# Biases of the attention layers added on GpSimd, and head sums inverted chunk by chunk, in a four-layer graph network

## Chip, cores, metric

The kernel runs on one core of a Trainium2 chip. The metric is the device time of one execution in microseconds (us), as a median of runs.

## What is computed

A graph of 3125 nodes of 128 features and 53125 edges (sorted by target node) goes through four layers, each with a residual and a layer norm:

```python
x = _layernorm(x + _L0_gnn_ref(x, W, b, src, dst, edge_weight))  # segment_sum of (x@W)[src]*w, + b
x = _layernorm(x + _L1_gnn_ref(...))                             # attention with 8 heads, then feed-forward
x = _layernorm(x + _L2_gnn_ref(...))                             # two GAT layers with pair norm
x = _layernorm(x + _L3_gnn_ref(...))                             # attention with 8 heads
```

The parts that the change touches are these lines of layer 1 (layer 3 has the first of them alone, with its own `Wo` and `bo`):

```python
head_out = jnp.where(zb > 0, wV / jnp.where(zb > 0, zb, 1.0), wV)
a = head_out.reshape(n, D) @ Wo + bo
hh = layer_norm(h + a, g1, b1)
ff = jax.nn.relu(hh @ W1 + c1) @ W2 + c2
return layer_norm(hh + ff, g2, b2)
```

`wV` is the sum over the edges of a node of the values times the scores, and `z` the sum of the scores.

## The kernel before

Nodes lie in 25 blocks of 128, cut into seven chunks (`CHUNKS`): six of four blocks and one of one. Edges lie in 416 tiles of 128, four to a group, 104 groups. The program is a row of phases, the same on every engine; each engine has its own list of instructions in the order in which its block of the program is written, and semaphores join them. Between the phases stand no barriers.

- `send`: the messages of layer 0 are made per source, and GpSimd adds them with indirect DMAs into four tables in DRAM (`agg_table`). SP loads the sources, and in the middle of its first groups (`load_rest`) nodes and all weights (`weight_loads`, L424).
- Layer 0's end: tables are summed, multiplied with `W0`, a row product adds the bias (`add_row`, L1428: a one-partition product of `ones` with the bias row), then the layer norm, and the tables of keys, values and queries (`tables`, L1466) are stored to DRAM.
- `attention(0)`: for every group GpSimd gathers key and value rows (L548), SP loads windows of queries, TensorE spreads them with one-hot matrices, DVE makes products and messages, and adds (L899) into `acc`, which holds for all nodes the weighted values (`acc[:, 0]`) and the score sums (`acc[:, 1]`).
- The attention's tail: `divide_by_sums`. TensorE transposes all 25 blocks of score sums to one column per head (L1474, `sel8`), DVE takes the maximum with 1e-30 (L1172) and the reciprocal (L1174) of all 200 columns, ACT spreads them over 16 features each (`spread_rden`, L722), then chunk by chunk TensorE brings them back to features by nodes (L1483), DVE multiplies `acc` (L1180), TensorE multiplies with `Wo` (L1489) and adds the bias with a row product (L1428), DVE adds the own `x` and takes the statistics (`layernorm`: L1129, L1105, L1109, L1115, L1117), and ACT normalises (L713). `staggered` writes these stages shifted by one chunk each into every engine's list.
- The feed-forward of layer 1: the normalised nodes are transposed (L1453) and scaled with `g1`, `b1` by ACT (L779) into `xT`; `feed_up` multiplies with `W1` (L1516), ACT takes the relu (L787), `feed_down` adds four products in PSUM for each block: `xT` with the identity (L1525), two halves with `W2` (L1527) and the row product of `c2` (L1428). DVE takes statistics from PSUM and ends two layer norms (`transformer_norms`, L1217, L1224). GpSimd adds `b2` to `xN` (L599) once the last chunk has been read.
- Two GAT layers (`gat`), with indirect gathers on GpSimd (L584), and a pair norm after each.
- The layer norm of layer 2, the tables of layer 3 (`biased_tables`), `attention(1)` and its tail, whose chunks SP stores to the output (L507).

The tail's lists come from these lines:

```python
staggered(divide_by_sums(0), residual(n_ln[1], project(Wo[0], row_bo[0]), n_nm[0].scaled), None, None, transposed(...))   # TensorE
staggered(divide_by_sums(0), None, layernorm(n_ln[1], nA))                                                              # DVE
spread_rden(0)                                                                                                          # ACT
staggered(normalise(n_ln[1], nA), None, None, affine_transposed)
```

`nodebuf` is one buffer of four parts of 3200 columns: `acc` takes the first two, `xT` the third and `nA` the fourth. During an edge pass of the attention `xT` and `nA` are not used.

## Time and profile before

| what | value |
|---|---|
| median of three runs | 3531.86 us (3525.09 to 3538.29) |
| profiled execution | 3523.55 us, its span 3521.6 us |
| busy: TensorE / DVE / ACT / GpSimd | 2408.0 / 1871.7 / 1663.6 / 2299.9 us |
| granted TensorE clock, mean | 0.797 |
| DMA, mean over the span | 128 GB/s |

The profile is of one execution. "Busy" is the time in which an engine worked on an instruction; waits are not in it. The granted clock is a share of TensorE's full speed. The phases follow one another at about: send 0 to 838 us, layer 0's end to 918, attention 923 to 1462, its tail and the feed-forward to 1597, tables to 1620, GAT layers 1624 to 2214 and 2255 to 2852, layer 2's norm and tables to 2908, attention 2913 to 3453, its tail to the end.

### The profile page before, as it was taken

What the parts mean: (1) busy time and instruction counts of PE and PEld (TensorE: products, weight loads), DVE (VectorE), ACT (ScalarE), POOL (GpSimd) and SP (SyncE); (2) the same over time, 40 slices, a digit from 0 to 9 for tenths busy, and PEclk for the clock granted to TensorE, in tenths of its full rate; (3) what the DMA queues carried; (4) which work ended last, traced back from release to release, by engine and by line L of the source; (5) the groups of instructions that cost most, each with busy time, mean ns of one, the idle gap of its engine ahead of it and who ended that gap; (6) DMA issues with size and microseconds to landing.
All of it is one profiled execution on the core that took longest, in us unless ns stands there. A gap on an engine that the chain in (4) does not pass through costs nothing.

```text
span 3521.6 us, 60019 instructions
## 1 busy us (share of the span) xinstructions
PE 2408.0 (68%) x13958; PEld 2077.8 (59%) x13958; DVE 1871.7 (53%) x5490; ACT 1663.6 (47%) x3850; POOL 2299.9 (65%) x2115
## 2 busy tenths in 40 slices
PE   3656666664777777785678777467777766777777
PEld 3555555554566666663567666356666645666666
DVE  2222222222467776543566667246766665777763
ACT  2332232231456665333465666346566555665652
POOL 4888888884477777304777773277777507777770
PEclk8565555556899999777887887778888778999996
DMA  8666666664455555205666662466666315555551
GB/s 223 108 106 106 103 104 107 104 91 92 141 155 157 154 158 154 71 0 136 163 154 150 160 157 64 109 161 155 154 155 156 94 38 164 156 158 154 158 150 31
DMA packets 555984, 449.88 MB, mean 128 GB/s; under 512 B 106504, under 2 KB 474678, under 8 KB 555318
## 3 DMA queue, kind: packets, MB, share of 16 engines
q0 software_dynamic: 126464, 191.83, 26.8%
q1 hardware_dynamic: 429366, 256.33, 26.7%
q8 instruction: 57, 0.93, 0.1%
q14 instruction: 97, 0.79, 0.1%
HBM read 395.04 MB, written 52.38 MB: 127 GB/s over the span
## 4 chain that ended last, share of the span: by engine, by line
POOL 23%; issue 11%; PE 8%; DVE 6%; DMA 5%; ACT 1%; DVEq 0%; SPq 0%; POOLq 0%; ACTq 0%
POOL nodebuf L584 13%; POOL rowbuf L548 6%; POOL rowbuf L584 4%; DMA nodebuf<-xs_table,src_idx 2%; PE psA L1346 2%; DMA rowbuf<-kv_table,idx 1%; PE psA L1350 1%; PE psQ L1358 1%; DVE nodebuf L1007 1%; DMA xd_table<-rowbuf 1%; PE psQ L1466 1%; DVE nodebuf L899 1%; DVE msg L990 1%; DVE msg L952 1%; PE psA L1428 0%
## 5 line engine op out<-in xcount | busy, mean ns | idle before, releaser
L548 POOL DMA_INDIRECT rowbuf<-kv_table,idx x832 | 805.5, 968 | 325.0 <-issue 235.6
L584 POOL DMA_INDIRECT nodebuf<-xs_table,src_idx x608 | 592.2, 974 | 376.4 <-DMA xd_table<-rowbuf 191.7
L561 POOL DMA_INDIRECT agg_table<-rowbuf,place x416 | 658.2, 1582 | 170.0 <-issue 120.7
L1268 PE MATMUL psQ<-winbuf,hotT 128*128 128x128 f32 x2496 | 422.2, 321 | 298.6 <-ACT hotT L629 245.9
L1268 PEld LDWEIGHTS psQ<-winbuf,hotT 128*128 128x128 f32 x2496 | 363.8, 224 | 380.6 <-issue 324.0
L629 ACT COPY hotT<-psT 128x512 f32<-128x512 f32 x312 | 182.5, 585 | 832.3 <-PE psT L1258 819.3
L613 ACT ACTIVATE hot<-iota,dst_rel 128x128 f32<-128x128 f32 x1664 | 525.5, 387 | 12.7 <-PE psQ L1358 12.5
L1286 PE MATMUL psA<-hot,msg 128*128 128x128 f32 x1664 | 356.5, 298 | 114.2 <-DVE msg L952 109.8
L899 DVE TENSOR_TENSOR nodebuf<-nodebuf,psA 128x256 f32 x832 | 349.0, 419 | 53.9 <-issue 3.8
L1346 PE MATMUL psA<-nodebuf,ident 128*128 128x260 f32 x608 | 213.6, 485 | 222.9 <-DMA nodebuf<-xs_table,src_idx 220.8
L1286 PEld LDWEIGHTS psA<-hot,msg 128*128 128x128 f32 x1664 | 265.0, 200 | 152.8 <-DVE nodebuf L899 104.1
L1298 PE MATMUL psA<-msg,score 128*128 128x128 f32 x832 | 206.0, 426 | 198.2 <-issue 136.3
L1288 PE MATMUL psA<-hot,score 128*128 128x128 f32 x1664 | 337.3, 286 | 0.0
L970 DVE SCALAR_TENSOR_TENSOR leaky<-psA,att 128x512 f32<-128x512 f32 x208 | 143.5, 690 | 313.9 <-PE psA L1350 303.2
L1298 PEld LDWEIGHTS psA<-msg,score 128*128 128x128 f32 x832 | 179.0, 317 | 221.6 <-issue 221.5
L620 ACT ACTIVATE hot<-hot,ones 128x512 f32<-128x512 f32 x416 | 297.6, 715 | 7.9
L1350 PEld LDWEIGHTS psA<-winbuf,hotT 128*128 128x128 f32 x1664 | 284.0, 240 | 21.7
L920 DVE TENSOR_TENSOR place<-off,src_f 128x4 int32<-128x4 f32 x104 | 17.2, 165 | 515.2 <-DMA agg_table<-rowbuf,place 514.2
L1358 PE MATMUL psQ<-hot,msg 128*128 128x128 f32 x1664 | 271.8, 316 | 20.1 <-DVE msg L990 11.4
L930 DVE TENSOR_TENSOR prod<-rowbuf,psQ 128x512 f32<-128x512 f32 x208 | 143.0, 688 | 258.5 <-DMA rowbuf<-kv_table,idx 256.9
L1346 PEld LDWEIGHTS psA<-nodebuf,ident 128*128 128x128 f32 x608 | 128.7, 235 | 257.1 <-issue 167.4
L1350 PE MATMUL psA<-winbuf,hotT 128*128 128x130 f32 x1664 | 280.2, 324 | 0.0
(227 smaller groups left out, 4218.0 us busy)
## 6 DMA issues: line engine op xcount, KB each, us to landing
winbuf<-xd_table SPq DMA_DIRECT2D x832, 65.0 KB
winbuf<-q_table SPq DMA_DIRECT2D x832, 64.0 KB
nodebuf<-in_src SPq DMA_DIRECT2D x104, 256.0 KB, 3.7
winbuf<-in_x SPq DMA_DIRECT2D x416, 64.0 KB
prod<-rel_table SPq DMA_DIRECT2D x104, 256.0 KB
score<-rel_table SPq DMA_DIRECT2D x104, 256.0 KB
rowbuf<-kv_table,idx POOLq DMA_INDIRECT x832
nodebuf<-xs_table,src_idx POOLq DMA_INDIRECT x608
```

The lines of the kernel that those rows point to most:

```text
L548: pool.indirect_dma_start(out=rows[s][:, k * width:(k + 1) * width], out_offset=None, in_=table, in_offset=bass.IndirectOffsetOnAxis(ap=id ...
L561: pool.indirect_dma_start(out=agg_table[k], out_offset=bass.IndirectOffsetOnAxis(ap=place[s][:, k:k + 1], axis=0), in_=rows[s][:, k * D:(k ...
L584: pool.indirect_dma_start(out=slot[:, k, :], out_offset=None, in_=xs_table[n][:, :], in_offset=bass.IndirectOffsetOnAxis(ap=src_idx[:, G * ...
L613: last = nc.scalar.activation(hot[s][:, k, :], iota[:, :], ACT.Square, bias=rel(i, s, k), scale=-1.0)
L899: V.tensor_tensor(d, d, psS[s % 2][:, k], ALU.add).then_inc(ns.acc_written.sem, 1)
L1268: last = mm(psQ[par][:, k * D:(k + 1) * D], hotT[par][:, k, :], window[s][:, k, :], start=True, stop=True)
L1286: last = mm(psS[par][:, k, 0, :], messages(s, k), hot[s][:, k, :], start=True, stop=True)
L1288: last = mm(psS[par][:, k, 1, :], weights(par, k), hot[s][:, k, :], start=True, stop=True)
L1298: last = mm(psA[par][:, k * D:(k + 1) * D], matched[par][:, k, :], msg[par][:, k, :], start=True, stop=True)
L1346: mm(psZ[par][:, k:k + 2, 0:GW], ident[:, :], ring[g % RING][:, k:k + 2, :], start=True, stop=False)
L1350: last = mm(psZ[par][:, k, 0:GW], hotT[par][:, k, :], wide_window[s][:, k, :], start=False, stop=k % 2 == 1)
L1358: last = mm(psQ[m % 2][:, k * P:(k + 1) * P], msg[m % 2][:, k, :], hot[m % SLOTS][:, k, :], start=True, stop=True)
```

## The change

- The bias rows `row_bo` and `row_c2` are gone. `bo` of both layers, `c2`, `g1` and `b1` are now loaded as 128 equal rows each (`bc_bo`, `bc_c2`, `bc_g1`, `bc_b1`).
- `own_with_bias` on GpSimd writes `x + bo` for all 25 blocks into the part of `nodebuf` that `xT` has (`own`), after the last product of the attention's tables and ahead of its gathers. The layer norm adds `own` instead of `xN`.
- The feed-forward's residual with its two biases, `nA * g1 + (b1 + c2)`, is made by GpSimd per chunk (`fed_of`) in the second part of `nodebuf` (`fed`). TensorE's identity and row products of `feed_down` are gone; DVE adds `fed` to the two `W2` products and writes the sum to `nA`, from which the statistics and the scaling now read.
- `b2` is added to `xN` right after the last gather, as the layer norm no longer reads `xN`.
- `head_sums` makes the maximum and the reciprocal per chunk (in the second halves of `psA`), as one more stage of `staggered` on TensorE and DVE; `spread_rden` is a stage on ACT.

```diff
+            (bc_bo[0][:, :], row("L1_gnn_bo").to_broadcast([P, D])), (bc_bo[1][:, :], row("L3_gnn_bo").to_broadcast([P, D])),
+            (bc_c2[:, :], row("L1_gnn_c2").to_broadcast([P, D])),
+            (bc_g1[:, :], row("L1_gnn_g1").to_broadcast([P, D])), (bc_b1[:, :], row("L1_gnn_b1").to_broadcast([P, D])),
...
+            def own_with_bias(n, ln, t):
+                pool.wait_ge(s_wts, 16 * len(weight_loads))
+                pool.wait_ge(n_ln[ln].norm_ready.sem, n_ln[ln].norm_ready.base + len(CHUNKS))
+                pool.wait_ge(n_tb[t].product_ready.sem, n_tb[t].product_ready.base + NB)
+                nc.gpsimd.tensor_tensor(own, xN[:, :, :], bc_bo[n][:, :].unsqueeze(1).to_broadcast([P, NB, D]),
+                                        ALU.add).then_inc(n_nm[n].own_ready.sem, 1)
+
             zero_acc(n_ln[0].z_ready, len(CHUNKS))
+            own_with_bias(0, 0, 0)
+            nc.gpsimd.tensor_tensor(bc_b1[:, :], bc_b1[:, :], bc_c2[:, :], ALU.add).then_inc(s_b1, 1)
             attention(0, 0)
-            for c, (b0, nb) in enumerate(CHUNKS):
-                if c == 0:
-                    pool.wait_ge(n_ln[1].added.sem, n_ln[1].added.base + len(CHUNKS))
...
+            def fed_of(c):
+                b0, nb = CHUNKS[c]
+                pool.wait_ge(n_ln[1].norm_ready.sem, n_ln[1].norm_ready.base + c + 1)
+                nc.gpsimd.tensor_tensor(fed[:, b0:b0 + nb, :], nA[:, b0:b0 + nb, :],
+                                        bc_g1[:, :].unsqueeze(1).to_broadcast([P, nb, D]), ALU.mult).then_inc(n_ff.gained.sem, 1)
+                pool.wait_ge(n_ff.gained.sem, n_ff.gained.base + c + 1)
+                nc.gpsimd.tensor_tensor(fed[:, b0:b0 + nb, :], fed[:, b0:b0 + nb, :],
+                                        bc_b1[:, :].unsqueeze(1).to_broadcast([P, nb, D]), ALU.add).then_inc(n_ff.fed_ready.sem, 1)
...
@@ scalar
-            staggered(normalise(n_ln[1], nA), None, None, affine_transposed)
+            staggered(spread_rden(0), None, None, normalise(n_ln[1], nA), None, None, affine_transposed)
...
@@ vector
+            def head_sums(n):
+                ns = n_nm[n]
+
+                def stage(c):
+                    b0, nb = CHUNKS[c]
+                    at = slice(b0 * HEADS, (b0 + nb) * HEADS)
+                    dve.wait_ge(ns.den_ready.sem, ns.den_ready.base + c + 1)
+                    V.tensor_scalar(den[:, at], up_psum[c % 2][:, 0:nb * HEADS], 1e-30, None, ALU.max).then_inc(ns.den_copied.sem, 1)
+                    dve.wait_ge(ns.den_copied.sem, ns.den_copied.base + c + 1)
+                    V.reciprocal(rden[:, at], den[:, at]).then_inc(ns.rden_ready.sem, 1)
+                return stage
...
-            staggered(divide_by_sums(0), None, layernorm(n_ln[1], nA))
+            staggered(head_sums(0), divide_by_sums(0), None, layernorm(n_ln[1], nA, own, n_nm[0].own_ready))
...
-                block_stats(n_ff.z_ready, c + 1, z, st, m, nb, n_ff.stats_ready, n_ff.var_ready)
+                dve.wait_ge(n_ff.z_ready.sem, n_ff.z_ready.base + c + 1)
+                dve.wait_ge(n_ff.fed_ready.sem, n_ff.fed_ready.base + c + 1)
+                V.tensor_tensor(z, zchunk(c)[:, 0:nb, :], fed[:, b0:b0 + nb, :], ALU.add).then_inc(n_ff.added.sem, 1)
+                block_stats(n_ff.added, c + 1, z, st, m, nb, n_ff.stats_ready, n_ff.var_ready)
...
@@ tensor
+                    for j in range(nb):
+                        last = mm(up_psum[c % 2][:, j * HEADS:(j + 1) * HEADS], acc[:, 1, (b0 + j) * P:(b0 + j + 1) * P], sel8[:, :],
+                                  start=True, stop=True)
+                    last.then_inc(ns.den_ready.sem, 1)
...
-                    mm(z, acc[:, 0, b * P:(b + 1) * P], w[:, :], start=True, stop=False)
-                    return add_row(z, bias[0:1, :])
+                return lambda z, b: mm(z, acc[:, 0, b * P:(b + 1) * P], w[:, :], start=True, stop=True)
...
-                reached(pe, n_ff.scaled, c - 1)
+                reached(pe, n_ff.added, c - 1)
                 for j in range(nb):
-                    z = zchunk(c)[:, j, :]
-                    mm(z, xT[:, (b0 + j) * P:(b0 + j + 1) * P], ident[:, :], start=True, stop=False)
                     for k in range(2):
-                        mm(z, ffT[c % 2][:, k, j * P:(j + 1) * P], W2[:, k, :], start=False, stop=False)
-                    last = add_row(z, row_c2[0:1, :])
+                        last = mm(zchunk(c)[:, j, :], ffT[c % 2][:, k, j * P:(j + 1) * P], W2[:, k, :], start=k == 0, stop=k == 1)
```

The list of TensorE after the last group of the second attention, before:

```order
L1474 MATMUL psT<-sel,nodebuf 128x8 x25
L1483 MATMUL psQ<-ident,nodebuf 128x128 x8
L1489 MATMUL psA<-Wo,nodebuf 128x128
L1428 MATMUL psA<-row_bo,ones 128x128
L1489 MATMUL psA<-Wo,nodebuf 128x128
L1428 MATMUL psA<-row_bo,ones 128x128
L1489 MATMUL psA<-Wo,nodebuf 128x128
L1428 MATMUL psA<-row_bo,ones 128x128
```

and with the change (L1519 are the sums, L1533 the divide products, L1538 the `Wo` products):

```order
L1519 MATMUL psA<-sel,nodebuf 128x8 x8
L1533 MATMUL psQ<-ident,nodebuf 128x128 x4
L1519 MATMUL psA<-sel,nodebuf 128x8 x4
L1533 MATMUL psQ<-ident,nodebuf 128x128 x4
L1538 MATMUL psA<-Wo,nodebuf 128x128 x4
L1519 MATMUL psA<-sel,nodebuf 128x8 x4
L1533 MATMUL psQ<-ident,nodebuf 128x128 x4
```

The 25 sum products stand in portions of four between the chunks, and no row product is left among the `Wo` products.

The list of GpSimd between the send pass and the first attention, before (L538 and L540 make constants, L561 is the send pass, L591 the clearing of `acc`, L548 the gathers):

```order
L538 AFFINE_SELECT upto<-upto 128x128
L540 AFFINE_SELECT sel<-sel 128x8
L561 DMA agg_table<-rowbuf,place 3328x128 x416
L591 MEMSET nodebuf 128x6400
L548 DMA rowbuf<-kv_table,idx 128x256 x16
```

and with the change (L604 is `own_with_bias`, L609 the sum of `b1` and `c2`):

```order
L545 AFFINE_SELECT upto<-upto 128x128
L547 AFFINE_SELECT sel<-sel 128x8
L568 DMA agg_table<-rowbuf,place 3328x128 x416
L598 MEMSET nodebuf 128x6400
L604 TENSOR_TENSOR nodebuf<-xN,bc_bo 128x3200
L609 TENSOR_TENSOR bc_b<-bc_b,bc_c 128x128
L555 DMA rowbuf<-kv_table,idx 128x256 x16
```

The two new adds stand ahead of the first gather; those of the second attention have the one of L604 at the same place.

## Rows read from the trace of the kernel before

**Rows 1.** Stretches: from:to, length, busy us and count of each engine, TensorE clock, DMA.
```profile
...
1462.00:1625.00 163.00, 129.01 (x528) 94.70 (x528) 64.30 (x274) 50.30 (x114) 8.31 (x8) 0.72 0.09 22
1625.00:2214.00 589.00, 418.52 (x2380) 369.62 (x2380) 370.47 (x1035) 333.51 (x752) 402.99 (x416) 0.82 0.56 141
...
3453.00:3521.60 68.60, 56.60 (x200) 45.22 (x200) 20.32 (x82) 16.49 (x40) 0.00 (x0) 0.51 0.08 24
...
```

**Rows 2.** Waits of GpSimd in the second attention, 2913 to 3453 us: total, times, longest.
```profile
POOL rowbuf L548 <- issue: 118.0, 387, 0.3
POOL rowbuf L548 <- DVE msg L952: 8.5, 28, 0.3
```

**Rows 3.** Timeline of TensorE, last stretch: start, us, what, out<-in, count, idle before.
```profile
3475.09 2.08 PE L1483 MATMUL psQ<-ident,nodebuf 128*128 128x128 f32 x8
...
3477.52 0.79 PE L1428 MATMUL psA<-row_bo,ones 1*128 1x128 f32 x2
...
3478.96 0.79 PE L1428 MATMUL psA<-row_bo,ones 1*128 1x128 f32 x2
...
3482.58 0.58 PE L1483 MATMUL psQ<-ident,nodebuf 128*128 128x128 f32 x1
```

**Rows 4.** Groups by form, 3453 to 3521.6 us: count, busy us, mean ns, idle before, releaser.
```profile
L1129 DVE TENSOR_TENSOR xN<-psA,xN 128x512 f32<-128x512 f32 x6 | 4.1, 690 | 20.6 <-PE psA L1428 20.6
```

**Rows 5.** Timeline of TensorE at the start of the last stretch.
```profile
3453.64 9.70 PE L1474 MATMUL psT<-sel,nodebuf 128*128 128x8 f32 x50 [2.33 <-DVE nodebuf L899]
3465.89 0.58 PE L1483 MATMUL psQ<-ident,nodebuf 128*128 128x128 f32 x1 [2.54 <-ACT nodebuf L722]
```

**Rows 6.** Timelines of DVE and of TensorE in the feed-forward.
```profile
1546.12 0.89 DVE L1105 BATCH_NORM_STATS2 stats<-psA 128x6 f32<-128x128 f32 x4 [13.62 <-PE psA L1428]
...
1548.91 0.49 PE L1525 MATMUL psA<-ident,nodebuf 128*128 128x128 f32 x2
1549.24 0.61 PE L1527 MATMUL psA<-W,winbuf 128*128 128x128 f32 x4
1549.78 0.48 PE L1428 MATMUL psA<-row_c,ones 1*128 1x128 f32 x2
1550.19 0.38 PE L1525 MATMUL psA<-ident,nodebuf 128*128 128x128 f32 x1
...
1552.11 0.16 DVE L1117 SCALAR_TENSOR_TENSOR shift<-mv,rstd 128x4 f32<-128x4 f32 x1
...
1592.25 0.29 DVE L1105 BATCH_NORM_STATS2 stats<-psA 128x6 f32<-128x128 f32 x1
```

**Rows 7.** Timelines of TensorE and GpSimd at the start of both attentions.
```profile
912.20 5.63 PE L1466 MATMUL psQ<-Wkvq,nodebuf 128*128 128x384 f32 x14 [0.30 <-ACT rowbuf L735]
...
923.23 1.02 POOL L548 DMA_INDIRECT rowbuf<-kv_table,idx  x1 [27.90 <-DMA idx<-src_idx]
...
2901.78 5.80 PE L1466 MATMUL psQ<-Wkvq,nodebuf 128*128 128x384 f32 x14 [0.26 <-DVE rowbuf L1165]
...
2912.78 0.96 POOL L548 DMA_INDIRECT rowbuf<-kv_table,idx  x1 [44.13 <-DMA idx<-src_idx]
```

**Rows 8.** GpSimd's line 599 (ns min/median/max, first and last start), a row of DVE's timeline.
```profile
L599 POOL TENSOR_TENSOR xN<-xN,bc_b x7: 459/1263/1270, 1526.3 to 1533.7; 128x512 f32<-128x512 f32 x6, 128x128 f32<-128x128 f32 x1
...
1531.66 0.84 DVE L1117 SCALAR_TENSOR_TENSOR shift<-mv,rstd 128x1 f32<-128x1 f32 x1
```

**Rows 9.** Timelines of SP and GpSimd in the send pass, and its stretch 40:60.
```profile
51.60 0.35 SPq L424 DMA_DIRECT2D bc_kvq<-in_L_gnn_bk  x1
...
52.47 0.43 SPq L424 DMA_DIRECT2D bc_kvq<-in_L_gnn_bq  x1
...
72.61 1.55 POOL L561 DMA_INDIRECT agg_table<-rowbuf,place  x1 [11.43 <-DVE place L920]
...
40.00:60.00 20.00, 0.78 (x8) 0.54 (x6) 0.00 (x0) 2.10 (x6) 15.14 (x11) 0.63 0.93 199
```

**Rows 10.** A stretch of the feed-forward, columns as in rows 1.
```profile
1545.00:1552.00 7.00, 7.00 (x40) 5.08 (x39) 4.96 (x26) 0.59 (x2) 0.00 (x0) 1.00 0.00 0
```

67 lines of the change are left out of this document (38 added, 29 removed).

## The prediction

> **What bounds the kernel now.** I read the stretches first [rows 1]. Five edge passes fill most of the span. During them GpSimd issues indirect DMAs most of the time: 402.99 us of the 589 us of the first GAT layer are busy, and the issues have 0.3 us between them. In the attention passes it never stops at all: in 540 us its only waits are the 0.3 us between two issues [rows 2]. The change touches no instruction of an edge pass, but it does touch what stands before one and what stands behind one. Behind the first attention lie 163 us and behind the second 68.6 us in which GpSimd and DMA do next to nothing and TensorE is busy most of the time (129.01 and 56.60 us), DVE little (64.30 and 20.32 us) [rows 1]. There the time is TensorE's. The steady chunk of the last stretch shows it [rows 3]: from one divide product (L1483) to the next 7.49 us pass, without a gap on TensorE. From one row product (L1428) to the next 1.44 us pass, which is a row product and a Wo product. Four such pairs are 5.76 us; the four divide products get the remaining 1.73 us, 0.43 us each, though they have the same 128x128 shape. DVE waits for it: before the six adds of this stretch (L1129, 690 ns each) it sat idle 20.6 us, all until a row product [rows 4].
>
> **Row products of the two attention layers.** Removed are 25 in each. Without them the Wo products stand back to back like the divide products, so I price them at 0.43 us. That is the nearest row: same shape, same engine state. A block falls from 1.44 to 0.43 us: 1.01 x 25 = 25.3 us a layer. Bounds: if a Wo product kept half of its pair's time, 18 us a layer; at the most 28 us. The end of the stretch is TensorE's in the new form too: a chunk needs 1.55 (sums), 1.73 (divide) and 1.73 us (Wo), 5.0 us, while DVE's 20.32 us over 6.25 chunks are 3.3 us a chunk, to which the chunkwise maximum and inversion add some 0.4.
>
> **Sums chunk by chunk.** The 50 passes of L1474 take 9.7 us on TensorE before anything else may go, and then TensorE waits 2.54 us until DVE has inverted all 200 sums and ACT has spread the first [rows 5]. The same passes remain, 8 of 50 per chunk (1.55 us), so what goes is only the wait of 2.54 us. The first chunks have gaps of their own (sums, DVE, ACT, divide, DVE, Wo, one after the other). Replaying the three queues with these durations gives 1 us of gain a layer; I keep 0 to 3. In sum 26.5 us for each layer.
>
> **Feed-forward.** Removed per block: the identity product (L1525) and the row product (L1428) [rows 6]. From one L1525 to the next are 1.28 us, 5.1 us a chunk; two W2 products alone take 0.54 us (from L1527 to L1428), 2.2 us a chunk. But DVE's chunk is 6.2 us long already (from the first statistics at 1546.12 to the last coefficient, L1117 at 1552.11), with some 0.7 us for copying the transpose, and it gains an add of 0.69 us: 7.6 us. The first six chunks now take (1592.25 - 1546.12)/6 = 7.69 us each [rows 6]. So only 0.1 us a chunk goes, under 1 us in all, and **DVE takes over as the bound**. What is won in full is the first chunk, whose products nothing hides: 2.9 us. In sum 3.5 us (bounds: 0, and 10 if the copies hide).
>
> The two adds of a chunk on GpSimd (1.26 us each, [rows 8]) run while the layer norm still has 5 us a chunk, and are over before the first feed-forward product is; the b2 adds move ahead, behind the last gather. The sum of b1 and c2 is one small op. All this is free as long as GpSimd has nothing else there, which [rows 1] shows (8 of 163 us busy).
>
> **What is added ahead of the gathers.** GpSimd must now write x + bias over 128x3200 after the last table product and before its first gather. No row has this size. A 128x512 add of GpSimd takes 1.263 us and a 128x128 one, the last of seven, 0.459 [rows 8]: by the slope 2.1 ns an element, 6.9 us; by the longer op alone 7.9. I take 6.9. The last table product ends at 917.8 and 2907.6, the first gather went at 923.23 and 2912.78 [rows 7]. Now it goes at 917.8 + 6.9 + 0.4 (b1 + c2) + 0.3 = 925.4 and 2907.6 + 6.9 + 0.3 = 2914.8. Since the gathers then run without a pause, this is passed on in full: +2.2 and +2.0 us (bounds 2 and 8 together).
>
> **Start.** The loads stand in SP's list ahead of the next source loads. Two broadcast loads take 0.87 us there, 0.44 each [rows 9]. Two loads more are +0.9 us, and if a row load costs nothing the three that become broadcasts make it 2.2. They also move 5 x 64 KB = 0.33 MB more; at the 199 GB/s of that stretch 1.7 us. GpSimd waits there 11.43 us for what these loads hold back [rows 9], and once it runs the send pass has no slack to catch up. Between 0.9 and 3.9 us; I take 2.
>
> **Waits of DVE on GpSimd.** The coefficient op of one value took 0.84 us instead of 0.16 [rows 6, 8]: it started at 1531.66, while seven GpSimd adds ran back to back, starting from 1526.3 to 1533.7, 1.23 us apart; the fifth of them ends when it ends, at 1532.50. The Trainium skill, SBUF — State Buffer, Who interferes with whom, says that a DVE instruction with two SBUF inputs and a GpSimd instruction that reads SBUF exclude one another for a whole instruction. The row fits. It speaks against this change: GpSimd adds now stand beside the last message products of the first attention and beside seven coefficient ops. One stall is up to 1.26 us, so 0 to 10 us for eight; most lie where TensorE is the bound, and I take 1.
>
> **Sum.** -26.5 - 26.5 - 3.5 + 4.2 + 2 + 1 = -49.3. The profiled execution took 3523.55 us (span 3521.6), giving 3474.3 for one like it. It lies 8.3 us below the median of the three runs shown, 3531.86, whose own spread is 13 us. The forecast for a median is 3531.86 - 49.3 = **3482.6**. About 0.5% (18 us) is what a measurement of this kernel can tell from no change.
>
> **Rivals.**
> A, TensorE's clock rises in the two tails. It is granted at 0.51 in the last stretch [rows 1], close to the lower of its two levels (1.2 of 2.4 GHz), though TensorE has next to no gap there; the feed-forward behind the first tail has 1.00 [rows 10]. With the row products gone, the wide products stand dense for 3.4 of every 5 us. At the faster level the chunk is DVE's, some 4 us: 5.5 and 8.5 us more are won, 3468. Against: narrow sum products now stand in every chunk, and the 0.51 of before was granted with such products in the stretch.
> B, the clock falls in the feed-forward. There TensorE's work drops from 5.1 + 1.7 us a chunk to half of 7.6. At 0.50 it would need about 8 us a chunk, transposes included, and the chain through ACT gets longer: 10 us by the replay, 3492.6. The Trainium skill, TensorE: Matmul & The Clock Gate, Part 1, What's actually happening, has the throttled state as the default that activity releases, which is the case for B; the trace has 1.00 here so far [rows 10]. For the forecast: wide 128x512 products of feed-up remain.
> C, the hops become the bound of the tails: sums, maximum, inversion, spreading on ACT, divide, multiply, Wo pass from engine to engine each chunk. ACT's spreading stands behind a normalisation of 1.65 us. If a chunk takes 6.5 instead of 5.0 us, 2 x 6.25 x 1.5 = 19 us are lost: 3501.4. Against: two chunks are in flight on each buffer pair.
> D, the GpSimd add in front of the gathers is far dearer than its slope says, for instance by 15 us each: +30 us, 3513 to 3520, about no change.
> E, slower: with less to do TensorE enters the first GAT layer at the low clock and stays there. It is busy 418.5 of 589 us at 0.82 [rows 1]; at 0.50 the same work needs 686 us, +97 us, 3580. It decides below a grant of 0.58, where its work fills the stretch. Against it: the clock was low already at the end of the tail before, and the GAT layer has its own dense products.
> That the change does not do what it says: the order of the instructions shows the products gone, so I leave 1%, inside D's time.
>
> **Numbers.** Forecast 0.60, A 0.14, B 0.12, C 0.07, D 0.05, E 0.02. The range reaches over A (3468 less 4 for the unknown prices) and B (3492 plus 4): 3464 to 3496, leaving out C, D, E. Faster by over 0.5% (under 3514) is the forecast, A, B and C and a part of D: 0.95; within it 0.03 (the rest of D); slower 0.02.
>
> **What would show it.** Right: no L1428-like product but those of layer 0 in TensorE's rows; 5.0 us from divide to divide product in the last stretch, and its length 42 us instead of 68.6; a GpSimd op of about 6.9 us ahead of each attention pass and first gathers 2 us later against the last table product; feed-forward chunks of 7.6 us ended by DVE. Wrong: a granted clock other than 0.50 in the tails or 1.00 in the feed-forward (A, B), TensorE idle between sums and divide in every chunk (C), a GpSimd op over 10 us (D), a GAT layer longer than 600 us (E).

## The result and the profile after

The changed kernel takes 3493.78 us, median of 4 runs (3481.61 to 3499.89), beside 3533.1 us for the kernel before in the same measurement: a ratio of 0.9895, 95% interval 0.9873 to 0.9917, or 39 us less. The forecast had 3482.6 and 49 us less, a ratio of 0.986, which lies outside the interval. The direction was right, and the gain comes from where the forecast had it; about a fifth of it is missing. Two later measurements of the unchanged pair gave 0.9872 (0.9849 to 0.9895; 3484.19 beside 3528.17) and 0.9880 (0.9861 to 0.9900; 3493.92 beside 3533.11), so the gain is 39 to 44 us.

The page of the profiled execution (span 3498.1 us), its busy times and, from the groups by form, what GpSimd now computes:

```profile
PE 2320.5 (66%) x13758; PEld 2015.9 (58%) x13758; DVE 1884.9 (54%) x5521; ACT 1669.5 (48%) x3850; POOL 2356.4 (67%) x2132
...
L604 POOL TENSOR_TENSOR nodebuf<-xN,bc_bo 128x3200 f32<-128x3200 f32 x2 | 13.9, 6930 | 63.8 <-PE psQ L1506 63.8
...
L616 POOL TENSOR_TENSOR nodebuf<-nodebuf,bc_g 128x512 f32<-128x512 f32 x6 | 7.6, 1270 | 31.4 <-ACT nodebuf L739 31.4
```

The own add takes 6.93 us (forecast 6.9). The stretches, columns as in [rows 1]: first attention, its tail with the feed-forward, first and second GAT layer with what follows, second attention, last tail, and then parts of that tail.

```profile
930.00:1488.00 558.00, 392.24 (x2908) 350.78 (x2908) 379.06 (x828) 318.35 (x718) 424.85 (x425) 0.96 0.53 147
1488.00:1617.00 129.00, 79.74 (x378) 59.89 (x378) 70.17 (x293) 50.80 (x114) 16.09 (x14) 0.77 0.11 28
...
3460.00:3498.10 38.10, 24.16 (x150) 23.40 (x150) 21.16 (x93) 16.80 (x40) 0.00 (x0) 0.72 0.14 43
3460.00:3470.00 10.00, 9.89 (x46) 9.89 (x47) 3.07 (x9) 1.85 (x3) 0.00 (x0) 0.50 0.00 0
3470.00:3476.00 6.00, 6.00 (x55) 6.00 (x55) 4.05 (x15) 2.20 (x3) 0.00 (x0) 0.98 0.00 0
3476.00:3480.00 4.00, 1.32 (x12) 1.23 (x12) 3.83 (x21) 2.35 (x6) 0.00 (x0) 1.00 0.04 13
```

The last stretch fell from 68.6 to 38 us, not to 42, because TensorE's granted clock no longer stays at 0.51: it is 0.50 for the first ten microseconds and then rises to 0.98. TensorE's timeline there (start, us, what) shows both levels and a new gap:

```profile
3460.11 3.58 PE L1519 MATMUL psA<-sel,nodebuf 128*128 128x8 f32 x16 [2.28 <-DVE nodebuf L926]
3463.55 2.06 PE L1533 MATMUL psQ<-ident,nodebuf 128*128 128x128 f32 x8
3465.40 1.71 PE L1519 MATMUL psA<-sel,nodebuf 128*128 128x8 f32 x8
3466.96 2.05 PE L1533 MATMUL psQ<-ident,nodebuf 128*128 128x128 f32 x8
3468.81 1.75 PE L1538 MATMUL psA<-Wo,nodebuf 128*128 128x128 f32 x8
3470.40 0.96 PE L1519 MATMUL psA<-sel,nodebuf 128*128 128x8 f32 x8
3471.21 1.14 PE L1533 MATMUL psQ<-ident,nodebuf 128*128 128x128 f32 x8
3472.19 1.06 PE L1538 MATMUL psA<-Wo,nodebuf 128*128 128x128 f32 x8
3473.08 0.96 PE L1519 MATMUL psA<-sel,nodebuf 128*128 128x8 f32 x8
3473.89 1.14 PE L1533 MATMUL psQ<-ident,nodebuf 128*128 128x128 f32 x8
...
3479.39 1.16 PE L1533 MATMUL psQ<-ident,nodebuf 128*128 128x128 f32 x8 [2.68 <-ACT nodebuf L750]
```

(Each product of this kernel is two records, so x8 are the four of a chunk.) At the low clock one round of sums, divide and `Wo` products takes 5.00 us (3465.40 to 3470.40), as the forecast had it, where the round of before, without the sums, took 7.49. At the high clock 2.68 us pass from one round of divide products to the next (3471.21 to 3473.89). Then TensorE waits 2.68 us for a spread by ACT: `L750` of the fifth chunk stands in ACT's list behind the normalisation of the first (3477.19 to 3478.84). DVE's part of that chunk had not been ready much earlier: the inversion that the spread reads (`L1206`) ran from 3477.29 to 3477.64. From there the chunk is DVE's and ACT's.

Where the whole time went shows only over several executions, since one differs from the next by several microseconds; the spans of those profiled differ by 35.6 us in the mean. I took four profiles of the kernel before and five of the changed one, and in each the same twelve marks. This table is worked out from the start times of those instructions (mean, smallest and largest, us):

```
stretch                                        before               after                diff  forecast
start .. last indirect DMA of the send pass    833.9                836.3                +2.5   +2
.. first gather of layer 1                      90.6 (90.0-91.1)     93.6 (92.3-95.0)    +3.0   +2.2
.. last of its 416 gathers                     529.7 (527.5-531.0)  535.8 (527.7-541.4)  +6.1    0
.. first head-sum product                       13.4 (13.0-13.8)     17.5 (17.0-17.9)    +4.1   +1
.. first GAT gather (tail and feed-forward)    163.5 (160.4-167.3)  128.5 (126.7-131.1) -35.0  -30
.. last gather of the first GAT layer            530.5 (529.0-531.3)  531.9 (531.3-532.8)  +1.4    0
.. first gather of the second GAT layer        102.1                102.0                -0.1    0
.. its last                                    531.0 (529.5-533.2)  533.2 (531.0-534.4)  +2.1    0
.. first gather of layer 3                     122.6 (121.6-123.8)  126.2 (125.9-126.4)  +3.5   +2.0
.. last of its 416 gathers                     528.7 (527.2-530.6)  533.8 (527.8-539.9)  +5.2    0
.. first head-sum product                       12.5 (11.7-13.2)     13.4 (13.1-13.7)    +0.9    0
.. end                                          68.0 (66.6-69.1)     38.7 (37.9-40.7)   -29.3  -26.5
sum                                                                                     -35.6  -49.3
```

The two stretches with the tails and the feed-forward gave more than forecast, 64.3 us instead of 56.5. Against this surplus of 7.8 us the rest is 21.5 us dearer than forecast: 0.5 at the start, 2.3 ahead of the gathers, 4.0 at the ends of the attention passes and 14.8 in the four gather passes. So the error of 10 us in the whole is small in part because two larger ones cancel.

The last three in order. First the end of the first attention pass. DVE's rows, then GpSimd's, in the profiled execution:

```profile
1472.16 0.98 DVE L926 TENSOR_TENSOR nodebuf<-nodebuf,psA 128x256 f32 x2
1473.06 8.13 DVE L979 TENSOR_TENSOR msg<-rowbuf,score 128x512 f32<-128x512 f32 x1
1481.11 0.67 DVE L957 TENSOR_TENSOR prod<-rowbuf,psQ 128x512 f32<-128x512 f32 x1
```
```profile
1472.31 0.95 POOL L555 DMA_INDIRECT rowbuf<-kv_table,idx  x1 [0.30 <-issue]
1473.28 8.21 POOL L622 TENSOR_TENSOR xN<-xN,bc_b 128x512 f32<-128x512 f32 x7
```

A message add (`L979`, two inputs in SBUF), which takes 0.68 us in the median, took 8.13: it began before the last gather was out and ended only in the last of the seven b2 adds that the change has moved right behind that gather (it ended at 1481.18, the train at 1481.50). TensorE's next product waited 8.14 us for it.

The second place is the time ahead of the gathers, with the own add as long as forecast and the gather right behind it:

```profile
923.38 6.94 POOL L604 TENSOR_TENSOR nodebuf<-xN,bc_bo 128x3200 f32<-128x3200 f32 x1 [24.20 <-PE psQ L1506]
930.28 0.45 POOL L609 TENSOR_TENSOR bc_b<-bc_b,bc_c 128x128 f32<-128x128 f32 x1
930.89 1.02 POOL L555 DMA_INDIRECT rowbuf<-kv_table,idx  x1 [0.16 <-issue]
```

The third is the four gather passes themselves, whose instructions did not change: 14.8 us, of which the attention passes have 11.3. Most of it is in every single gather. GpSimd's gathers of both attention passes, before and with the change (ns: smallest, median and largest):

```profile
L548 POOL DMA_INDIRECT rowbuf<-kv_table,idx x832: 944/946/1469, 923.2 to 3441.9; - x167
```
```profile
L555 POOL DMA_INDIRECT rowbuf<-kv_table,idx x832: 952/957/1477, 930.9 to 3446.7; - x167
```

The median gather takes 946 ns in all four profiles of before and 953 or 957 in the five of the changed kernel. In the GAT layers it is 945 and 952 to 955. Over the 1664 gathers of the four passes this is 11.5 us more in the mean, when each gather of over 1.05 us is counted with the mean of the others. The experiments below show which part of the change brings it.

The rest, 3.1 us in the mean and the larger part of the scatter, is in long gathers. Part of a gather's time depends on what DVE does beside it. The two rows of GpSimd and the row of DVE of one moment of the first pass:

```profile
1070.97 0.96 POOL L555 DMA_INDIRECT rowbuf<-kv_table,idx  x1 [0.30 <-issue]
1072.23 1.37 POOL L555 DMA_INDIRECT rowbuf<-kv_table,idx  x1 [0.30 <-issue]
```
```profile
1072.08 0.69 DVE L979 TENSOR_TENSOR msg<-rowbuf,score 128x512 f32<-128x512 f32 x1
```

The gather that starts while a message add runs takes 1.37 us instead of 0.96. In this pass 50 of the 416 gathers took over 1.05 us, and in 48 of these cases a message add was the DVE instruction beside them; in the first profile of the kernel before there were 23 long ones. A message add starts on average some 10.3 us after the first gather of its group, and two groups take 10.0 us in the median: small shifts decide whether it falls just ahead of a group's first gather or just behind.

### The profile page after: what moved, and what is told of

It reads as the page before. It is cut to its first block, busy times and chain, and to the rows that moved or that the text cites. A ratio compares the mean times of both kernels' runs of the same rounds, so it can differ in the third digit from the quotient of the medians.

```text
span 3498.1 us, 59674 instructions
## 1 busy us (share of the span) xinstructions
PE 2320.5 (66%) x13758; PEld 2015.9 (58%) x13758; DVE 1884.9 (54%) x5521; ACT 1669.5 (48%) x3850; POOL 2356.4 (67%) x2132
## 4 chain that ended last, share of the span: by engine, by line
POOL 25%; issue 12%; PE 7%; DVE 5%; DMA 4%; ACT 1%; DVEq 0%; POOLq 0%; SPq 0%
POOL nodebuf L591 11%; POOL rowbuf L555 9%; POOL rowbuf L591 5%; DMA nodebuf<-xs_table,src_idx 2%; PE psA L1386 2%; PE psA L1390 2%; PE psQ L1398 1%; DVE nodebuf L1034 1%; DMA xd_table<-rowbuf 1%; DVE msg L1017 1%; PE psQ L1506 1%; DMA rowbuf<-kv_table,idx 1%; DMA rowbuf<-xs_table,src_idx 0%; DVE stats L1132 0%; ACT xN L739 0%
## 5 line engine op out<-in xcount | busy, mean ns | idle before, releaser
L555 POOL DMA_INDIRECT rowbuf<-kv_table,idx x832 | 826.8, 994 | 253.3 <-issue 249.6
L591 POOL DMA_INDIRECT nodebuf<-xs_table,src_idx x608 | 593.1, 975 | 372.2 <-DMA xd_table<-rowbuf 187.4
```

Of the source, the lines that this page charges most:

```text
L555: pool.indirect_dma_start(out=rows[s][:, k * width:(k + 1) * width], out_offset=None, in_=table, in_offset=bass.IndirectOffsetOnAxis(ap=id ...
L591: pool.indirect_dma_start(out=slot[:, k, :], out_offset=None, in_=xs_table[n][:, :], in_offset=bass.IndirectOffsetOnAxis(ap=src_idx[:, G * ...
```

## The experiments

In all of them the stretches are those of the table; "before" and "changed" are its means. Times are compared only within one measurement, on one chip.

**The pair again.** No edit.

> The kernel before, unchanged, for a second profile of it. It tells how far two executions differ in the stretches that the comparison rests on. In the first profile the 416 gathers of an attention pass took 527.5 us (layer 1) and 529.2 us (layer 3) from the first start to the last; in the profile of the changed kernel 541.4 and 536.4 us. Theory 1 (a difference between executions): the second profile of before has passes that differ from the first by several us, and a median gather that may differ from 0.946 us. Theory 2 (the change causes it): both passes again within 1 us of 527.5 and 529.2, median gather 0.946.

> The changed kernel, unchanged, on the same chip as the other runs of this call. Time 0.987 to 0.992 of before. Theory 1 (difference between executions): gather passes of another length than 541.4 and 536.4 us, nearer to 530. Theory 2 (cause in the change): 541 and 536 again. Both: the last message add of DVE in the first attention pass takes some 8 us again, beside seven GpSimd adds; it is due to the order of the instructions and not to chance.

> The changed kernel once more, unchanged, for a third profile and beside the next runs. Its two profiles so far had 50 and 51 gathers of over 1.05 us in the first attention pass and took 541.4 and 540.3 us for it; the run with the b2 adds moved, whose instructions are the same up to the end of that pass, had 24 and took 530.9 us. Theory 1 (chance of the execution, nothing of the change): 528 to 542 us, not tied to 541. Theory 2 (this program falls into it each time): 540 to 542 us and about 50 long gathers.

> The kernel before, for one more profile. Theory 1 (chance): gather passes anywhere from 528 to 540 us. Theory 2 (the change lengthens them): 527 to 532 us.

> The changed kernel, for one more profile. Theory 1 (chance): gather passes anywhere from 528 to 540 us. Theory 2 (the change lengthens them): layer 1 at 536 to 542 us.

> As for the profile of before in this call: 528 to 540 by chance, 527 to 532 if the change is the cause.

> As for the profile of the changed kernel in this call: 528 to 540 by chance, layer 1 at 536 to 542 if the change is the cause.

Measured for the two attention passes: before 527.5 and 529.1, 531.0 and 530.6, 529.6 and 527.2, 530.8 and 527.7 us; changed 541.4 and 536.4, 540.3 and 527.8, 536.0 and 539.9, 527.7 and 531.6, 533.8 and 533.5 us. Neither theory holds as it was put; each has a part of it. The 541 is no property of the program, since one execution had 527.7: the changed kernel scatters over 14 us where the one before scatters over 4. In the first profile of each, message adds that began within the last microsecond ahead of a group's first gather were 71 of 104 in the first pass of the changed kernel and 29 in that of before, and over the nine executions the passes with more of them tend to be the longer ones (25 of 104 at 527.7 us). Why an execution falls into that phase more or less often isn't settled.

The median gather is another matter, and belongs to the program. It is 946 ns in all nine profiles of kernels that do not have the 128x3200 own add on GpSimd (the four of before, two of the kernels with one part only, and the three below with that add on DVE), and 953 to 957 in all nine of those that have it (the five of the changed kernel, both versions of the b2 adds, the own add made twice, and the kernel with no part but the row products). Put into the kernel before, the own add brings it; moved to DVE, it takes it away again, in the GAT passes too. In each profile this is 9 to 16 us over the four passes. Why a gather is longer behind such an add, and why two of the five profiles of the changed kernel have 957 and three 953, stays open.

**The b2 adds.** First moved behind the feed-forward input adds, then left in place with a wait between them:

```diff
-            for b0, nb in CHUNKS:
-                nc.gpsimd.tensor_tensor(xN[...], xN[...], bc_b2 ...).then_inc(n_ff.xb_ready.sem, 1)
             for c in range(len(CHUNKS)):
                 fed_of(c)
+            for b0, nb in CHUNKS:
+                nc.gpsimd.tensor_tensor(xN[...], xN[...], bc_b2 ...).then_inc(n_ff.xb_ready.sem, 1)
```
```diff
-            for b0, nb in CHUNKS:
+            for c, (b0, nb) in enumerate(CHUNKS):
+                if c:
+                    pool.wait_ge(n_ff.xb_ready.sem, n_ff.xb_ready.base + c)
```

> The changed kernel with the seven b2 adds of GpSimd behind the seven pairs of feed-forward input adds instead of right behind the last gather. Theory (GpSimd adds shut DVE out of its two-input ops): the message add of DVE behind the last gather takes 0.7 us instead of 8.13, the head sums start 13.3 us behind the last gather instead of 17.9, and the kernel gains 4.6 us (3 to 7), 0.13%. Rival (the end of the pass is bound by the last rows' arrival and TensorE, the long add is covered): the head sums start at the same distance of 17 to 18 us and nothing is gained. The b2 adds then stand at some 1530 us beside the first feed-forward ops of DVE, which may lose up to 1 us.

> The changed kernel with a wait of each b2 add of GpSimd for the one before it, so that the seven no longer stand back to back. Theory (a message add of DVE that meets a train of adds of GpSimd without waits gets its turn only when the train ends): the message add takes 0.7 to 2 us instead of 8.1, and the head sums start 13 to 14 us behind the last gather instead of 17.8. Rival (each add shuts DVE out and the next takes over at once, whatever the wait): 8 us again, 17.8.

Moved: the message add takes 0.7 us, and the head sums start 13.1 us behind the last gather, as they do before the change. The whole kernel gains nothing that shows: 3483.87 beside 3484.19, where 3 to 7 us less were expected. In its profile the next stretch is 131.2 us, where the changed kernel has 126.7 to 131.1; whether the 4.4 us are given back there or lost in the scatter is open. Its first pass, whose instructions are those of the changed kernel, took 530.9 us. With waits, DVE's rows at the same place:

```profile
1463.87 2.04 DVE L981 TENSOR_TENSOR msg<-rowbuf,score 128x512 f32<-128x512 f32 x1
...
1468.62 1.14 DVE L977 TENSOR_SCALAR clipped<-raw 128x32 f32<-128x32 f32 x1
1469.69 0.96 DVE L928 TENSOR_TENSOR nodebuf<-nodebuf,psA 128x256 f32 x2
1470.57 1.06 DVE L981 TENSOR_TENSOR msg<-rowbuf,score 128x512 f32<-128x512 f32 x1
```

2.04 us instead of 8.13, and the head sums 13.6 us behind the last gather. So the long add comes from the train without a gap, and a semaphore wait between its adds opens it. The whole time, 3489.18 beside 3493.92 us, isn't clear of noise: the ratio to the kernel before is 0.9880 (0.9859 to 0.9901) here and 0.9880 (0.9861 to 0.9900) without the waits.

**The own add.** On DVE behind the last table copy; on DVE with the b2 adds beside it; and twice on GpSimd:

```diff
-            own_with_bias(0, 0, 0)
-            nc.gpsimd.tensor_tensor(bc_b1[:, :], bc_b1[:, :], bc_c2[:, :], ALU.add).then_inc(s_b1, 1)
             attention(0, 0)
+            nc.gpsimd.tensor_tensor(bc_b1[:, :], bc_b1[:, :], bc_c2[:, :], ALU.add).then_inc(s_b1, 1)
...
             tables(0)
+            own_with_bias(0, 0, 0)
             dve.wait_ge(s_zeroed, 1)
```
```diff
             own_with_bias(0, 0, 0)
+            dve.wait_ge(n_nm[0].own_ready.sem, n_nm[0].own_ready.base + 1)
+            for b0, nb in CHUNKS:
+                V.tensor_tensor(xN[...], xN[...], bc_b2 ...).then_inc(n_ff.xb_ready.sem, 1)
```
```diff
+                nc.gpsimd.tensor_tensor(own, xN, bc_bo[n] ...).then_inc(n_nm[n].own_first.sem, 1)
+                pool.wait_ge(n_nm[n].own_first.sem, n_nm[n].own_first.base + 1)
                 nc.gpsimd.tensor_tensor(own, xN, bc_bo[n] ...).then_inc(n_nm[n].own_ready.sem, 1)
```

> The changed kernel with the add of x and the output bias (128x3200) on DVE, behind its last table copy, instead of on GpSimd ahead of the gathers. Theory: the add takes about 4.3 us on DVE (a 128x512 add takes 0.69), which waits there for the first gathered rows anyway, and the first gather goes 5.4 us behind the last table product, as before the change, instead of 7.5 us. The gain is 2.2 + 2.0 = 4.2 us, 0.12% (2 to 6). Rival: the first gather waits for what the table stores need, which has moved too (the DVE add stands in front of nothing there), and nothing is gained; or the pass starts its DVE work 4 us later and never catches up, +4 us a pass.

> The changed kernel with both the add of x and output bias and the seven b2 adds on DVE ahead of the first gathered rows, none of them on GpSimd. Against the run with only the first of them on DVE: head sums 13.1 us behind the last gather, where they stand already there by its profile, so nothing there; no GpSimd adds beside the feed-forward either. Theory: first gathers 2.5 us earlier than in the changed kernel in both layers, no message add of 8 us, feed-forward not disturbed: 5 to 10 us faster than the changed kernel, 0.980 to 0.985 of before. Rival: 8 us of DVE work ahead of the pass is more than the first rows leave it; the pass ends 4 us later, no gain over the changed kernel in layer 1.

> The changed kernel with the 128x3200 add of GpSimd ahead of each attention made twice, into the same place. Theory (work ahead of the gathers is passed on in full): first gathers 7.0 us later in each layer, 13 to 15 us in all, 0.4% slower than the changed kernel. Rival (the later start is made up in the pass): passes shorter by part of it, under 7 us in all.

On DVE: 3470.34 beside 3484.19 us for the changed kernel, 13.9 us instead of the 4.2 expected. The add takes 3.49 us there:

```profile
923.42 3.49 DVE L1234 TENSOR_TENSOR nodebuf<-xN,bc_bo 128x3200 f32<-128x3200 f32 x1 [0.73 <-DMA q_table<-rowbuf]
```

By its profile the first gathers come 3.0 and 1.8 us earlier, as expected. Another 4.5 us were not foreseen: the head sums start 13.0 us behind the last gather. The small sum of b1 and c2 now stands ahead of the b2 adds, with a wait behind it, and the message add at the last gather got its turn. A later one fell into the middle of the seven adds:

```profile
1464.79 0.68 DVE L971 TENSOR_TENSOR msg<-rowbuf,score 128x512 f32<-128x512 f32 x1
...
1470.59 0.75 DVE L971 TENSOR_TENSOR msg<-rowbuf,score 128x512 f32<-128x512 f32 x1
```
```profile
1464.98 0.80 POOL L603 TENSOR_TENSOR bc_b<-bc_b,bc_c 128x128 f32<-128x128 f32 x1
1465.86 8.26 POOL L615 TENSOR_TENSOR xN<-xN,bc_b 128x512 f32<-128x512 f32 x7
```

It took 0.75 us, though adds ran on GpSimd from 1465.86 to 1474.12; this time an add of GpSimd was held, the fifth, with 1.72 us instead of 1.27. What DVE meets in a train is thus not always the wait to its end: the add that was held through began ahead of the train's first add, this one in its middle. The other 4.6 us of the gain are what the gathers have less: with a median of 946 ns instead of 953 the four passes of this profile have 8.5 us less, counted as above, than the profile of the changed kernel beside it, and the scatter of the long ones takes part of it back. With the b2 adds on DVE too: 3471.9 us, ratio 0.9831 (0.9810 to 0.9853) against 0.9819 (0.9794 to 0.9844), no further gain. Twice on GpSimd: 3506.22 beside 3493.92 us, 12.3 us more, with ratios to before of 0.9911 (0.9886 to 0.9936) and 0.9880 (0.9861 to 0.9900), which just overlap. The trace is clearer: the first gathers come 6.4 and 7.1 us later, 13.5 in all, and its passes are not shorter than those of the changed kernel (536.0 and 538.7 us). Work ahead of the gathers is passed on nearly in full.

**The parts alone,** each put into the kernel before. Row products of the attention layers out; sums chunk by chunk; the feed-forward part:

```diff
-                    mm(z, acc[...], w[:, :], start=True, stop=False)
-                    return add_row(z, bias[0:1, :])
+            return lambda z, b: mm(z, acc[...], w[:, :], start=True, stop=True)
```
```diff
-            staggered(divide_by_sums(1), residual(n_ln[3], project(Wo[1], row_bo[1]), n_nm[1].scaled))
+            staggered(head_sums(1), divide_by_sums(1), residual(n_ln[3], project(Wo[1], row_bo[1]), n_nm[1].scaled))
```
```diff
-                    mm(z, xT[...], ident[:, :], start=True, stop=False)
                     for k in range(2):
-                        mm(z, ffT[...], W2[:, k, :], start=False, stop=False)
-                    last = add_row(z, row_c2[0:1, :])
+                        last = mm(zchunk(c)[:, j, :], ffT[...], W2[:, k, :], start=k == 0, stop=k == 1)
```

> The kernel before with one part of the change: the output bias of the two attention layers is added to x on GpSimd ahead of the gathers, and the 25 row products of each are gone. Sums of the weights at once, feed-forward as before. Theory 1 (the tails were TensorE's at the low clock): each tail is 25 us shorter, and 4 more where the clock rises in it; against that +3.1 and +2.6 us ahead of the gathers and 1 us at the start: 44 to 52 us less than before, 1.3 to 1.5%. The clock question: if the dense products alone lift the clock, the last stretch has a grant well over 0.50 here too; if it needs the chunkwise sums, it stays at 0.50 to 0.52. Rival (the row products were cheap, the sums' wait was dear): under 25 us.

> The kernel before with one part of the change: sums of the weights made, inverted and spread chunk by chunk. Row products stay. Theory 1 (as predicted): TensorE is busy all along either way, only the wait of 2.5 us at the front goes, partly: 0 to 3 us a layer, together 0.0 to 0.2%, clock 0.50 in the tails. Rival: the dense product train of the tail begins at once, the clock rises in it and the tail gets shorter by 10 us or more.

> The kernel before with one part of the change: feed-forward input with bias made on GpSimd, added on DVE; identity and row products of the feed-forward gone. The b2 adds stay at their old place, behind the last sum of the attention's tail. Theory (DVE bounds the chunk at 7.6 to 7.8 us either way): only the first chunk's products are won, 3 us, less 1.3 us for three broadcast loads at the start: 0 to 4 us, 0.0 to 0.1%. Rival 1 (TensorE falls to the low clock between its products and DVE waits for it): up to 10 us slower. Rival 2 (TensorE was the bound): 15 us and more faster.

Row products: 3491.66 beside 3526.79 us, ratio 0.9900 (0.9880 to 0.9920), 35 us. Sums: 3524.35, 0.9985 (0.9971 to 0.9999), 2.4 us. Feed-forward: 3521.56, 0.9987 (0.9971 to 1.0004), 5.2 us, not clear of nothing. Together 43 us, as much as the whole change. The first is less than the 44 to 52 us that I expected. In its profile the tails are 24 us shorter each and 3.9 us go ahead of the gathers, as the theory had it. What the theory had not is that the gathers have the median of 953 ns here: 9.4 us more over the four passes than in the mean of before, about what is missing from the 44. The last stretches of the three, in this order, whole and in a part:

```profile
3447.00:3490.10 43.10, 27.13 (x149) 26.27 (x149) 19.39 (x80) 16.50 (x40) 0.00 (x0) 0.66 0.13 38
...
3471.00:3483.00 12.00, 6.46 (x36) 5.89 (x36) 11.39 (x56) 8.15 (x23) 0.00 (x0) 0.86 0.28 83
```
```profile
3465.00:3530.80 65.80, 56.11 (x200) 44.71 (x200) 22.02 (x93) 16.79 (x40) 0.00 (x0) 0.52 0.08 25
...
3477.00:3489.00 12.00, 12.00 (x43) 9.53 (x43) 3.98 (x14) 2.20 (x3) 0.00 (x0) 0.50 0.00 0
```
```profile
3456.00:3511.40 55.40, 44.01 (x199) 35.94 (x199) 19.86 (x80) 16.50 (x40) 0.00 (x0) 0.65 0.10 29
...
3468.00:3480.00 12.00, 11.08 (x59) 9.15 (x60) 4.44 (x14) 4.99 (x9) 0.00 (x0) 0.84 0.00 0
```

Without row products the clock rises; with row products and chunkwise sums it stays at 0.50, though TensorE is busy all of 12 us. The third is a tail whose instructions are those of before: here the clock rose, to a mean of 0.84 in the 12 us shown and of 0.87 in the next 12, and the stretch lasted 55.8 us from the first head sum instead of 68.0. So the old form can have the high clock too. Over all profiles of this study the clock rose in each of the 24 tails without row products, for 10 us and more. Of the twelve tails with them it did so for 17 us in this one, for under 7 us in the two of the second profile of before, and in none of the other nine. The 24 us of the kernel without row products thus hold some gain by the clock beside that of the products; how much of each, the run doesn't tell apart.

**The start.** On top of the own add on DVE, all weight loads moved in SP's list:

```diff
             def load_rest():
...
-                for dst, src in weight_loads:
-                    sp.dma_start(dst, src).then_inc(s_wts, 16)
...
             turns(sp, fetch_sources, load_rest)
+            for dst, src in weight_loads:
+                sp.dma_start(dst, src).then_inc(s_wts, 16)
```

> The version with the own add on DVE, and all weight loads moved in SP's list from the start of the send pass to behind its last source loads. Theory (these loads hold back the source loads and with them GpSimd, which never catches up): SP issues for the weights for 16 us, from 45.6 to 61.5 us in the changed kernel; the idle time of GpSimd of 17 us there shrinks by 10 to 16, and the whole kernel by as much, 0.3 to 0.45%: 3455 to 3461 where the version with the loads early has 3470. It would show that the two added and three widened loads cost 0.4 to 0.5 us each on the path. Rival (the idle time is due to the loads of x, 7 us on SP ahead of them, or the late weights hold the sum stage back): nothing is gained, or lost up to 10 us.

3457.86 us, ratio 0.9781 (0.9759 to 0.9803): 36 us less than the changed kernel beside it, and 75 less than before. GpSimd in the changed kernel and in this one, at the same time:

```profile
56.76 1.55 POOL L568 DMA_INDIRECT agg_table<-rowbuf,place  x1 [0.30 <-issue]
75.45 1.55 POOL L568 DMA_INDIRECT agg_table<-rowbuf,place  x1 [17.14 <-issue]
```
```profile
57.25 1.55 POOL L568 DMA_INDIRECT agg_table<-rowbuf,place  x1 [0.30 <-issue]
59.10 1.55 POOL L568 DMA_INDIRECT agg_table<-rowbuf,place  x1 [0.30 <-issue]
```

The gap of 17 us is gone (it was 13.9 in the profile with the own add on DVE and the loads early), and the send pass ends at 822.5 us instead of 837.8 there; over all profiles with the loads early it ends between 832.1 and 837.8. Against the version with the own add on DVE alone, at 0.9819 of before, this is 13 us, within the 10 to 16 expected. It is the fastest version of the study, and it beats both kernels.

## Why the prediction was right or wrong

**What bounds the kernel.** Right. Between the passes TensorE held the end, and the price of the row products was right too: at the clock of 0.50 the round took the 5.00 us of the forecast, with 1.75 us for the four `Wo` products, 0.44 each against 0.43. That the run without row products alone shortens each tail by 24 us, against the 25.3 of the text, is in part luck, since the clock rose in it. The sums chunk by chunk gave 2.4 us for both layers; the sum had about 1 a layer.

**The clock in the tails.** The forecast kept 0.50 and had rival A with 0.14. What happened is A and C together. The clock rose after some ten microseconds in the last tail (0.98 from 3470 to 3476), the chunk fell to 2.68 us, and then the hops took over, with TensorE waiting 2.68 us for ACT's spread and DVE busy in 3.83 of the 4 us from 3476 to 3480. The two tails with the feed-forward gave 7.8 us more than forecast, under the 14 of A. The argument against A, that narrow sum products stand in every chunk, was wrong: they stand in the stretch with 0.98. The Trainium skill, TensorE: Matmul & The Clock Gate, Part 1, What's actually happening, has the throttled state as the default that activity releases. The traces here don't contradict it, but busy time alone doesn't tell the cases apart: with row products a stretch that was busy for all of 12 us had 0.50 (the second of the three profiles above), and in the changed kernel 9.89 busy of 10 us were followed by 0.98. Row products go with the low clock in most tails and not in all; that they are its cause isn't shown.

**Feed-forward.** DVE became the bound as forecast: 46.55 us for six chunks in the profiled execution (first statistics 1538.57, those of the last chunk 1585.12), 7.76 us each against the 7.6 of the text and 7.69 before. Rival B's clock came too, but cost little, since DVE had the chunk:

```profile
1538.00:1585.00 47.00, 25.38 (x124) 18.12 (x122) 37.37 (x173) 17.38 (x44) 0.00 (x0) 0.79 0.00 1
```

From the first statistics to the first GAT gather it is 78.5 us, 78.4 before, so in these two profiles the whole gain of that stage lies ahead of it. The 1.00 on which the text built was one state of the kernel before, though. From the first to the last `W2` product its four profiles took 46.9 and 47.0 us at a mean clock of 1.00, and 52.7 and 52.0 us at 0.84 and 0.89. The changed kernel took 44.5 to 45.1 us at 0.80 to 0.84. In the mean that is 4.9 us less, and the part alone gave 5.2 us (not clear of nothing), where the sum had 3.5: the change also takes away what a low clock cost here.

**Ahead of the gathers.** The duration was right to 0.1 us; the cost was +3.0 and +3.5 instead of +2.2 and +2.0, 2.3 us too little in all. Passed on in full holds: the add made twice cost 12.3 us by the medians and 13.5 by the first gathers, where 13.9 were added.

**The start.** +2.5 us against 2. The mechanism, loads in SP's list that hold GpSimd back, is shown by moving them all: 13 to 15 us.

**Waits of DVE on GpSimd.** This is the first step that failed. The text priced one stall at up to 1.26 us, one GpSimd add, and took 1 us for all. The stall was 8.13 us, nearly the whole train of seven adds, and the end of the first attention pass moved by 4.1 us. (That of the second, which has no such train, moved by 0.9; nothing here shows why.) The row that I went by (0.84 instead of 0.16 us, [rows 8]) showed a wait that ended with one add, and I took the unit from it. But that instruction had begun in the middle of a train, as the add of 0.75 us did; the one that was held for 8.13 us began ahead of the first add. I had not asked what comes at the train's start. The Trainium skill, SBUF — State Buffer, Who interferes with whom, has the order of issue decide who blocks, and the lock last for a whole instruction. The runs agree on the kind of instruction that is hit, one with two SBUF inputs, but not on the rest: the one held began at 1473.06, ahead of the first b2 add at 1473.28, and it was held through six adds where the section has one instruction.

**The passes.** This is the second step, and the larger one. The text said that the change touches no instruction of an edge pass, passed starts on in full and kept the lengths of the passes, a term of nothing. The attention passes came out 6.1 and 5.2 us longer in the mean, the GAT passes 1.4 and 2.1, together 14.8. Of this 11.5 us are gathers that take 953 to 957 ns each instead of 946, and that comes from the own add on GpSimd: all nine profiles with it have it, none of the nine without. The text priced that add at 2 us a layer for its place ahead of the gathers; the longer gathers behind it cost more than that place. The other 3.1 us are gathers and message adds that meet, which differ as much between executions of one kernel (5.6 to 17.9 us in a first pass of the changed one); that the change adds to them isn't shown. Why gathers are longer behind the own add is open.

**Rivals D and E** did not come: the own add is 6.93 us, and the clock of the stretch from 1617 to 2250 is 0.81, 0.82 before in the GAT layer [rows 1].

## What to carry to other kernels

Price a bias that rides as a single-row product by what the products beside it take without it; here, at the granted clock of 0.50, a row product and its partner took 1.44 us where the partner alone takes 0.44. When work goes to GpSimd, look for three things: whether it stands ahead of a chain of indirect DMAs that never pauses, where all of it is paid; whether it forms a train without waits beside two-input DVE instructions; and whether the instructions behind it still take what they took, since 7 ns more on each of 1664 gathers are 12 us. Compare medians of the unchanged instructions, not only their count. And look at what the queue that feeds such a chain carries at the start: 16 us of weight loads, moved behind it, were worth about a third of the whole change.

## What the runs showed of the hardware that was not expected

- A DVE instruction with two inputs in SBUF that began ahead of seven GpSimd adds on end was held into the last of them (8.1 us, in all five profiles of the changed kernel). Where each of these adds waited on a semaphore it took 2.04 us. One that began in the middle of such a train took 0.75 us, and a GpSimd add beside it 1.72 us instead of 1.27. A one-input scalar op of DVE took 1.14 us instead of 0.17 beside the adds with waits.
- The issue of an indirect DMA on GpSimd takes 0.95 us, and up to 1.5 beside such a DVE instruction.
- The same issue takes 946 ns in the median in kernels without a 128x3200 add on GpSimd ahead of the gathers, and 953 to 957 in those with it, to the end of the program (nine profiles each). Together with the long ones, passes with the same instructions took from 525.8 to 541.4 us.
- TensorE's clock stayed at 0.50 through 12 us of TensorE being busy without a gap when single-row products were among its work, and rose to 0.98 with 128x128 and 128x8 products only; in one tail of the old form it rose for 17 us too, and that tail was 12 us shorter.
- A 128x3200 add of two SBUF inputs takes 6.93 us on GpSimd and 3.49 on DVE.
